# One hand-placed activation table load moved from the tail to directly behind the last exponential

**Trace summary.** One profiled execution on the slowest core, in us unless ns is written; L12 is line 12 of the kernel. 1 busy time (PEld: TensorE's weight loads), 2 busy tenths in 40 slices (PEclk: granted clock), 3 DMA queues, 4 the chain that ended last, 5 costly groups with the idle time before them and its releaser, 6 DMA issues.

```text
span 98.6 us, 3280 instructions; the slowest of 8 cores (97.8 to 98.6 us)
## 1 busy us (share of the span) xinstructions
PE 88.9 (90%) x1266; PEld 67.3 (68%) x1266; DVE 80.8 (82%) x270; ACT 67.4 (68%) x156; POOL 29.8 (30%) x83
## 2 busy tenths in 40 slices
PE   6998799998998979979899989999999994899990
PEld 6986556756797969856654653544467784999990
DVE  6557999999999898979999999999956355367971
ACT  1424665445676987987979568377879999676590
POOL 7651573560040295455535410101041100020000
DMA  2989892000000000000000000000000000000000
GB/s 36 270 176 390 243 309 95 11 0 7 7 0 0 23 4 7 6 4 7 0 0 7 0 7 0 0 7 0 7 0 7 0 7 3 0 0 0 10 27 27
DMA packets 2384, 4.19 MB, mean 43 GB/s; under 512 B 320, under 2 KB 1856, under 8 KB 2368
## 3 DMA queue, kind: packets, MB, share of 16 engines
q1 hardware_dynamic: 1936, 3.64, 13.0%
q10 hardware_dynamic: 432, 0.34, 1.2%
HBM read 3.72 MB, written 0.13 MB: 39 GB/s over the span
## 4 chain that ended last, share of the span: by engine, by line
DVE 39%; PE 27%; issue 9%; POOL 8%; DMA 7%; ACT 6%; SPq 1%; DVEq 0%; POOLq 0%; ACTq 0%
DVE mx L862 17%; PE ps L1239 8%; DMA xs<-in_x 7%; PE ps L1207 6%; PE ps L1193 4%; DVE psel L800 4%; PE ps L1249 4%; DVE repl L793 3%; POOL tmp L459 2%; DVE tmp L459 1%; PE ps L1178 1%; DVE val L828 1%; ACT L762 1%; ACT L749 1%; POOL xq L621 1%
## 5 line engine op out<-in xcount | busy, mean ns | idle before, releaser
L862 DVE TENSOR_REDUCE mx<-ps 128x2 f32<-128x1024 f32 (+1 forms) x20 | 23.7, 1217 | 0.0
L739 ACT ACTIVATE pt<-ps 128x512 f32<-128x512 f32 (+3 forms) x30 | 19.3, 684 | 2.6 <-PE ps L1193 1.4
L1207 PE MATMUL ps<-pt,vg 128*32 128x128 f32 (+3 forms) x240 | 11.9, 302 | 0.2 <-ACT pt L739 0.2
L1110 PE MATMUL ps<-xT,qT 128*128 128x512 f32 (+3 forms) x24 | 9.3, 501 | 0.5 <-ACT qT L672 0.3
L1125 PEld LDWEIGHTS ps<-vo,pselT 128*128 128x128 f32 x72 | 8.6, 191 | 1.5 <-DVE xs L812 0.8
L684 ACT ACTIVATE prob<-ps,negm 128x128 f32<-128x128 f32 (+7 forms) x8 | 5.8, 740 | 5.5 <-DVE repl L793 4.3
L1125 PE MATMUL ps<-vo,pselT 128*128 128x129 f32 x72 | 9.3, 278 | 0.3 <-DVE xs L812 0.3
L1178 PE MATMUL ps<-kst,qst 64*64 64x512 bf16 (+1 forms) x96 | 8.2, 357 | 0.8 <-ACT qst L515 0.5
L1193 PE MATMUL ps<-qst,kst 64*128 64x64 bf16 (+3 forms) x240 | 8.5, 196 | 0.5 <-ACT pt L739 0.2
L1193 PEld LDWEIGHTS ps<-qst,kst 64*128 64x128 bf16 x240 | 5.4, 94 | 4.9 <-ACT pt L739 2.0
L762 ACT ACTIVATE hid<-ps 128x128 f32<-128x128 f32 x22 | 5.6, 277 | 3.5 <-PE ps L1239 3.2
(11 more groups left out here) (177 smaller groups left out, 207.5 us busy)
## 6 DMA issues: line engine op xcount, KB each, us to landing
w<-in_wts SPq DMA_DIRECT2D x1, 1024.0 KB, 10.6
w<-in_wts SPq DMA_DIRECT2D x1, 962.0 KB, 7.9
xq<-in_xp SPq DMA_DIRECT2D x1, 640.0 KB, 5.1
xs<-in_x SPq DMA_DIRECT2D x2, 128.0 KB, 2.9
xs<-in_x SPq DMA_DIRECT2D x1, 256.0 KB, 6.4
cst<-in_place SPq DMA_DIRECT2D x1, 160.0 KB, 7.5
w<-in_wqkvo ACTq DMA_DIRECT2D x1, 132.0 KB, 3.0
w<-in_wqkvo ACTq DMA_DIRECT2D x1, 128.0 KB, 3.3
```

The lines of the kernel that those rows point to most:

```text
L739: nc.scalar.activation(pt[:, n % NPT, :, :, 0:wdt], two("s2", n, 2 * CH).rearrange("p (a n q) -> p a n q", a=2, n=4)[:, :, :, 0:wdt], ACT. ...
L862: v.tensor_reduce(mx[:, g, p:p + pairs, part_].rearrange("p (i y) -> p y i", y=2), two("m", n, 2 * CH).rearrange("p (y i k) -> p y i k", y ...
L1110: last = mm(bank[:, 0:wdt], qT[:, n * P:(n + 1) * P], xT[:, k0:k0 + wdt], start=True, stop=not diag)
L1207: last = mm(bank[32 * i:32 * i + 32, :, at:at + half], vg[:, kb, 4 * quad + i, :], pt[:, n % NPT, :, i, 0:half], start=first, stop=final)
```

**Starting point.**

- median of 3 runs: 100.19 us (100.17 to 100.43)
- profiled execution, its time: 100.42 us
- its span, slowest core (core 5): 98.6 us (all cores 97.8 to 98.6)
- busy: TensorE, VectorE, ScalarE, GpSimd: 88.9, 80.8, 67.4, 29.8 us
- granted TensorE clock on core 5: 1.000
- table loads of ScalarE, start: 2.12 (L650), 80.70 (L749), 82.22 (L762), 94.84 (L751); 1.28 us each

**Computes.**

```python
def _gelu(x):
    return jax.nn.gelu(x, approximate=False)
...
logits = jnp.nan_to_num(xf @ gate_w.T)
probs = jax.nn.softmax(logits, axis=-1)
topv, topi = jax.lax.top_k(probs, K)
topv = topv / (topv.sum(-1, keepdims=True) + 1e-08)
wts = jnp.zeros((N, E), x.dtype).at[jnp.arange(N)[:, None], topi].add(topv)
o0 = _gelu(xf @ e0_up.T) @ e0_down.T
o1 = jax.nn.silu(xf @ e1_w1.T) * (xf @ e1_w2.T) @ e1_down.T
o2 = _gelu(_gelu(_gelu(xf @ e2_l1.T) @ e2_l2.T) @ e2_l3.T) @ e2_l4.T
o3 = _gelu(_gelu(xf @ e3_down.T) @ e3_up.T) @ e3_out.T
moe = wts[:, 0:1] * o0 + wts[:, 1:2] * o1 + wts[:, 2:3] * o2 + wts[:, 3:4] * o3
```

**Change tried.**

```diff
-v2.23 e2.24 v2.24 s2.27@6 e2.25 gate.0@1 base.0 logits.0 e2.26 e2.27 logits.1 logits.2 logits.3 s2.28@4 s2.29@2 logits.4 v2.25 v2.26 v2.27 e2.28 e2.29 v2.28
-win.0 gtanh.0 v2.29 hb.0@1 back.2@3 sums.3 weights.0 inverse.2 heads.2 act.0 hb.1@7 back.3@5 hb.2@2 act.1 inverse.3 weights.1 act.2 hb.3@0 heads.3 hb.4@1
...
-weights.16 act.26 weights.17 glu.2 act.27 act.28 down.4@5 down.5@2 glu.3 down.6@3 act.29 out.4 out.5 table.0 down.7@4 out.6 out.7
+v2.23 e2.24 v2.24 s2.27@6 e2.25 gate.0@1 base.0 logits.0 e2.26 e2.27 logits.1 logits.2 logits.3 s2.28@4 s2.29@2 logits.4 v2.25 v2.26 v2.27 e2.28 e2.29 table.0
+v2.28 win.0 gtanh.0 v2.29 hb.0@1 back.2@3 sums.3 weights.0 inverse.2 heads.2 act.0 hb.1@7 back.3@5 hb.2@2 act.1 inverse.3 weights.1 act.2 hb.3@0 heads.3
...
+hb.29@1 act.25 weights.16 act.26 weights.17 glu.2 act.27 act.28 down.4@5 down.5@2 glu.3 down.6@3 act.29 out.4 out.5 down.7@4 out.6 out.7
```

More of the change, by code:

```diff
@@ L174 @@
 takeQ2.7 proj.0@5 x2.0 s2.21@6 e2.20 s2.22@1 x2.1 e2.21 v2.18 e2.22 v2.19 root.4 s2.23@3 x2.2 s2.24@6 v2.20 v2.21 xfT.0@5 takeF.0 s2.25@1 e2.23 s2.26@3 v2.22
-v2.23 e2.24 v2.24 s2.27@6 e2.25 gate.0@1 base.0 logits.0 e2.26 e2.27 logits.1 logits.2 logits.3 s2.28@4 s2.29@2 logits.4 v2.25 v2.26 v2.27 e2.28 e2.29 v2.28
-win.0 gtanh.0 v2.29 hb.0@1 back.2@3 sums.3 weights.0 inverse.2 heads.2 act.0 hb.1@7 back.3@5 hb.2@2 act.1 inverse.3 weights.1 act.2 hb.3@0 heads.3 hb.4@1
-aoT.1@4 hb.5@6 act.3 act.4 hb.6@3 weights.2 win.1 takeA.1 act.5 proj.1@5 weights.3 hb.7@4 silu.0 x2.3 act.6 win.2 x2.4 root.5 hb.8@7 win.3 silu.1 hb.9@0 x2.5
@@ L178 @@
[L178 to L181, removed]
@@ L182 @@
-weights.16 act.26 weights.17 glu.2 act.27 act.28 down.4@5 down.5@2 glu.3 down.6@3 act.29 out.4 out.5 table.0 down.7@4 out.6 out.7
+v2.23 e2.24 v2.24 s2.27@6 e2.25 gate.0@1 base.0 logits.0 e2.26 e2.27 logits.1 logits.2 logits.3 s2.28@4 s2.29@2 logits.4 v2.25 v2.26 v2.27 e2.28 e2.29 table.0
+v2.28 win.0 gtanh.0 v2.29 hb.0@1 back.2@3 sums.3 weights.0 inverse.2 heads.2 act.0 hb.1@7 back.3@5 hb.2@2 act.1 inverse.3 weights.1 act.2 hb.3@0 heads.3
+hb.4@1 aoT.1@4 hb.5@6 act.3 act.4 hb.6@3 weights.2 win.1 takeA.1 act.5 proj.1@5 weights.3 hb.7@4 silu.0 x2.3 act.6 win.2 x2.4 root.5 hb.8@7 win.3 silu.1
@@ new lines @@
+hb.9@0 x2.5 win.4 hb.10@6 act.7 hb.11@1 hb.12@4 weights.4 act.8 weights.5 act.9 hb.13@3 act.10 weights.6 act.11 act.12 xfT.1@0 weights.7 takeF.1 act.13
+down.0@5 weights.8 hb.14@2 gate.1@4 hb.15@6 glu.0 logits.5 hb.16@3 hb.17@1 base.1 act.14 logits.6 glu.1 hb.18@0 logits.7 down.1@2 logits.8 act.15 act.16
+hb.19@3 hb.20@6 act.17 logits.9 act.18 act.19 out.0 win.5 hb.21@5 win.6 gtanh.1 hb.22@7 act.20 act.21 down.2@4 weights.9 win.7 act.22 hb.23@6 down.3@1 out.1
+win.8 weights.10 weights.11 silu.2 hb.24@2 out.2 hb.25@3 weights.12 hb.26@7 weights.13 win.9 act.23 hb.27@0 hb.28@6 weights.14 act.24 weights.15 out.3 silu.3
```

**Predicted.** The prediction took ScalarE's table loads around the gate's tanh, for which TensorE waits, as the bound. Its terms, -1.28 for the load and +0.05 for VectorE's head products, gave -1.23: 98.95 us predicted, range 98.7 to 99.4.

**Outcome.** New time over old: 0.9879, so faster.

The kernel after the change takes 99.15 us (median of 4 runs, 98.90 to 99.27), against 100.31 us for the kernel before (4 runs). The ratio is 0.9879, interval 0.9848 to 0.9910: 1.2% faster. The prediction was 98.95 us with a range of 98.7 to 99.4.

A forecast was written before the change was run, and what follows sets the result against it.

The forecast's parts named there:

- The load at the tail: ScalarE's load at 94.84, ending at 96.12 and feeding nothing: it goes as well, for no gain.
- strongest way to a slower kernel: Automatic placement ignores the hand-placed set: one load more ahead of the Gelus, 101.5 us; slower in all 0.03.
- TensorE could take the whole gain: TensorE's next product would start at 82.82 instead of 84.10, behind its last product's end (82.58): all 1.28 us taken.
- The dense stretch: TensorE from 84.10 to 96.30, busy 12.16 of 12.20 us: shifts whole, and the output behind it.
- the gain at the Gelu: ScalarE at the first Gelu: the load at 82.22 falls away, so it gains 1.28 us.
- what VectorE holds back: Head products behind the tanh stay, ending at 83.28; the transpose wants 83.34: at most about 0.1 us lost.
- The sum: Whole kernel: -1.28 + 0.05 = -1.23, so 98.96 us, with 0.1 more or less for rearranged waits.

**Why the prediction was right, and where two sizes were off.**

**The main cause.** The kernel became faster because one table load of 1.28 us went from between the gate's tanh and the first Gelu, where TensorE stood waiting 1.52 us for ScalarE. The hand-placed load of the Gelu and Tanh set serves both functions, so ScalarE loads once (at 80.46 us) where it loaded twice (80.70 and 82.22). What shows it: with a second load put back by hand, ahead of the tanh, the stretch from ScalarE's first load behind the exponentials to VectorE's last sums went from 13.02 us to 14.31 (14.27 before the change), and the kernel took 100.46 us, no faster than the 100.34 us of the kernel before.

**The load at the tail was worth nothing, as said.** With only that load taken out, the kernel of before took 100.31 us (ratio 0.9999); with it put back into the changed kernel, 99.12 us against 99.15. It stood behind ScalarE's last work and nothing waited for it. Of the 2.5 us that ScalarE's busy time fell, half were this load.

**The automatic placement counts the hand-placed set, as said.** The prediction's strongest way to a slower kernel was that both automatic loads would still come, for about 101.5 us. In the trace after the change no load follows the one at 80.46 us. The reverse is not tidied up: a load written by hand was carried out where its set was already there (at 93.33 us, with the tail load put back into the changed kernel).

**TensorE could take the whole gain, as said.** Counted from the start of ScalarE's first load behind the exponentials, TensorE ran out of other work after 1.88 us in both kernels (82.58 - 80.70 and 82.34 - 80.46). Its first product of Gelu results started 3.40 us behind the load before and 1.98 after, so only 0.10 us of the wait was left. The dense stretch from the projection of the attention output to the last sums was shifted whole: 9.57 us before, 9.56 after.

**First size that was off: the gain at the Gelu.** The prediction took the gain at the first Gelu as 1.28 us, the duration of the load. It measured 1.41: the first Gelu came 2.82 us behind the first load's start before, 1.41 after. With nothing between them, the Gelu starts 0.12 us behind the start of the 0.20 us tanh; with a load between them, the load waits for the tanh's end and the Gelu for the load's. With both loads ahead of the tanh the distance was 2.69 us, which sets this second part, what the load costs beside its own time, at 0.13 us.

**Second size that was off: what VectorE holds back.** The prediction saw that the transpose of the attention output waits for head products which stand on VectorE behind a step that waits for the tanh, and which so do not move. With a gain of 1.28 us the transpose would start at 83.34, and they end at 83.28. So it allowed at most 0.1 us and put 0.05 into the sum. The loss measured 0.18: from TensorE's first product of Gelu results to the projection it took 1.30 us before and 1.48 after. TensorE came 1.42 us earlier and not 1.28, so it ran further into this wait. With the head products put ahead of the waiting step it took 1.30 us again, and the stretch from the first load to the last sums fell from 13.02 to 12.85 us.

**The sum.** The two errors nearly cancel. In the trace it is 1.42 us up to TensorE's first product of Gelu results, less 0.18 up to the projection, plus 0.01 behind it: 1.25 us, against 1.23 predicted. That the total fits so closely is owed to this and not to right sizes of the terms, and it is only in part chance, since the extra gain ran into VectorE's wait and was lost there. The time of 98.95 us came out at 99.15, still in the range of 98.7 to 99.4. The prediction had started from a median of 100.19 us; measured again, before stood at 100.31, which is 0.12 of the 0.20 us by which it is off. The medians differ by 1.16 us, and the ratio's interval (0.9848 to 0.9910) is too wide to tell that from 1.25. The spans of the slowest cores, 98.6 and 97.2 us, differ by more than 1.25 because these cores also reached the first load at different moments, 80.70 and 80.46 us, on work that was not changed.

**The price of a switch.** A switch of table set cost its load of 1.28 us and no further idle time of note. The last exponential ended at 80.68 us and the load began at 80.70, and in each trace the tanh began within 0.02 us of the load's end. A second load to another set made the stretch 1.29 us longer. In the Trainium skill, "ScalarE: Activation LUTs", section "What ACT_TABLE_LOAD costs", a load is put at about 1283 ns, with some 1380 ns of drain beside it at every switch to another set, about 2.66 us together. The first part agrees with every load here. The second does not show in this kernel, and the measurement decides. Between tanh and Gelu, 0.20 - 0.12 = 0.08 us of the two activations overlap, and that overlap is part of what a load between them takes away. The same section says that activations in a row overlap by about 93 ns, and the trace is near that.

**What to carry to other kernels.**

When two functions in a row on ScalarE are each served by an automatic load, look for one set that holds both and load it by hand ahead of the first; the prize here was one load and the overlap that it had broken, and it is real only where some engine waits for the second function. Two loads of the same duration can be worth 1.25 us and nothing: ask of each who waits behind it. And when one engine's wait is shortened, look for what hangs on the step that did not move, here VectorE's work behind the tanh, because it becomes the next wait; work in an in-order queue that does not need the late result can be put ahead of the step that does.

**What the runs showed of the hardware.**

A switch of table set cost 1.28 us and little more: 0.02 us on either side of the load, and 2.57 us for two loads back to back. A load between two short activations cost another 0.13 us, of which 0.08 was their overlap. A load written by hand was carried out, for 1.28 us, although its set was already active. From the first load behind the exponentials to the last sums, the eight cores agreed within 0.02 us in every profiled run. The moments at which they began that stretch, counted from each core's own first instruction, differed by up to 0.95 us within one profiled run (79.91 to 80.86 us). So a stretch counted from an event in the trace showed an effect of 0.17 us that the time of the whole kernel did not tell apart.
